# Layer 1 query and key norms: key units ahead of and around the token norm, GpSimd normalises

## The edit

The order of units is new: 32 of keys, then two of keys to one of queries until the keys run out, then the rest of the queries. After every fourth of the first 32 units one token tile is turned, its high part kept by ScalarE and its low part by VectorE. GpSimd scales the token tiles in place of VectorE. The key weights come in four loads of 512 columns, each with its own semaphore, and are split into high and low column set by column set. The query weights' load moves from ScalarE's queue to SyncE's, behind these four, and GpSimd makes their high part too, after the last token tile; TensorE waits for the token norm and the query weights' low part at the first query unit. `Norm`'s loops are cut into methods for one tile (`turn`, `keep_high`, `keep_low`, `scale_tile`, `find_moments`) with the same instructions.

```diff
+    def scale_tile(self, engine, t):
+        engine.wait_ge(self.rstd_done, t * self.SETS // TT + 1)
+        wait_for(engine, self.turned, t + 1 - self.slots)
+        engine.tensor_scalar(self.xn[:, t % self.slots, :], self.m.x[:, t, :], self.moments[:, t, 0:1], self.rstd[:, t:t + 1],
+                             ALU.subtract, ALU.mult).then_inc(self.xn_done, 1)
+
+    def keep_low(self, dve, t):
+        m, at = self.m, slice(t * P, (t + 1) * P)
+        dve.wait_ge(self.high_done, t + 1)
+        dve.tensor_tensor(m.x_low[:, :, at], self.tile(t), m.x_high[:, :, at].bitcast(F32),
+                          ALU.subtract).then_inc(self.low_done, 1)
...
-    units = [("k", g, t) for g in range(sets) for t in range(key_tiles)] + [
-        ("q", g, t) for g in range(sets) for t in range(TT)]
-    turn_at = sets * key_tiles + 8
-
-    ends = [n for n, u in enumerate(units) if n + 1 == len(units) or units[n + 1][:2] != u[:2]]
+    of_keys = [("k", g, t) for g in range(sets) for t in range(key_tiles)]
+    of_queries = [("q", g, t) for g in range(sets) for t in range(TT)]
+    units = of_keys[:RMS_FIRST]
+    while len(units) < len(of_keys) + len(of_queries):
+        n_keys = sum(kind == "k" for kind, _, _ in units)
+        n_queries = len(units) - n_keys
+        units += of_keys[n_keys:n_keys + 2] + of_queries[n_queries:n_queries + 1]
+
+    ends = sorted({unit[:2]: n for n, unit in enumerate(units)}.values())
+    key_ends = [n for n in ends if units[n][0] == "k"]
+    turn_at = key_ends[-1] + 8
+    roots_before_turn = ends.index(key_ends[-1]) + 1
+    per_tile = RMS_FIRST // TT
+    tile_after = {per_tile * (t + 1) - 1: t for t in range(TT)}
...
-                sp.dma_start(wk[:], dram["wk_all"]).then_inc(k_loaded, 16)
+                for g in range(sets):
+                    columns = slice(g * BANK, (g + 1) * BANK)
+                    sp.dma_start(wk[:, columns], dram["wk_all"][:, columns]).then_inc(k_loaded[g], 16)
+                sp.dma_start(wq[:], dram["wq_all"].rearrange("(c p) n -> p c n", p=P)).then_inc(q_loaded, 16)
                 weights.sync_first(sp)
...
 
             @block.tensor
             def _(pe):
-                norm.tensor(pe)
-                norm.ready(pe)
-                pe.wait_ge(low_done, 1)
                 for n, (kind, g, t) in enumerate(units):
+                    if kind == "k" and t == 0:
+                        pe.wait_ge(k_low_done, g + 1)
                     if (kind, g, t) == ("q", 0, 0):
-                        pe.wait_ge(low_done, 2)
+                        norm.ready(pe)
+                        pe.wait_ge(q_low_done, 1)
                     wait_for(pe, squared, n - 3)
                     columns = slice(g * BANK, (g + 1) * BANK)
                     rows = slice(t * P, (t + 1) * P)
...
                     last.then_inc(unit_ready, 1)
                     if n == turn_at:
-                        pe.wait_ge(rms_done, sets)
+                        pe.wait_ge(rms_done, roots_before_turn)
                         for half in range(2):
                             pe.transpose(turn_bank[half][:, 0:P], k_rms[:, half * P:(half + 1) * P], m.ident[:]).then_inc(turned, 1)
+                    if n in tile_after:
+                        norm.turn(pe, tile_after[n])
 
             @block.scalar
             def _(act):
-                act.dma_start(wq[:], dram["wq_all"].rearrange("(c p) n -> p c n", p=P)).then_inc(q_loaded, 16)
-                act.wait_ge(k_loaded, 16)
-                act.copy(wk_high[:], wk[:]).then_inc(high_done, 1)
-                norm.scalar(act)
-                act.wait_ge(q_loaded, 16)
-                act.copy(wq_high[:], wq[:]).then_inc(high_done, 1)
+                def split_keys(g):
+                    columns = slice(g * BANK, (g + 1) * BANK)
+                    act.wait_ge(k_loaded[g], 16)
+                    act.copy(wk_high[:, columns], wk[:, columns]).then_inc(k_high_done, 1)
+
+                split_keys(0)
+                split_keys(1)
 
                 def root(n):
                     act.wait_ge(added, ends[n] + 1)
...
                     act.wait_ge(unit_ready, n + 1)
                     wait_for(act, added, n - 3)
                     act.activation(squares[:, n % 4, :], unit_bank[n % 4][:], ACT.Square).then_inc(squared, 1)
+                    if n in tile_after:
+                        norm.keep_high(act, tile_after[n])
+                    if n in (4, 8):
+                        split_keys(n // 4 + 1)
                     if n - 2 in ends:
                         root(ends.index(n - 2))
                     if n == turn_at + 2:
...
 
             @block.vector
             def _(dve):
-                norm.vector(dve)
+                norm.find_moments(dve)
 
                 def invert(n):
                     dve.wait_ge(root_done, n + 1)
...
                     dve.wait_ge(squared, n + 1)
                     dve.tensor_reduce(sums_of(unit), squares[:, n % 4, :].rearrange("p (h d) -> p h d", h=per_set), AX_X,
                                       ALU.add).then_inc(added, 1)
+                    if n - 2 in tile_after:
+                        norm.keep_low(dve, tile_after[n - 2])
                     if n - 4 in ends:
                         invert(ends.index(n - 4))
                 invert(len(ends) - 1)
...
             def _(pool):
                 pool.memset(eps_columns[:, 0:1], RMS_EPS).then_inc(cleared, 1)
                 pool.memset(eps_columns[:, 1:2], RMS_EPS * P).then_inc(cleared, 1)
+                def split_keys(g):
+                    columns = slice(g * BANK, (g + 1) * BANK)
+                    pool.wait_ge(k_high_done, g + 1)
+                    pool.tensor_tensor(wk_low[:, columns], wk[:, columns], wk_high[:, columns].bitcast(F32),
+                                       ALU.subtract).then_inc(k_low_done, 1)
+
+                split_keys(0)
                 norm.gpsimd(pool)
-                pool.wait_ge(high_done, 1)
-                pool.tensor_tensor(wk_low[:], wk[:], wk_high[:].bitcast(F32), ALU.subtract).then_inc(low_done, 1)
-                pool.wait_ge(high_done, 2)
-                pool.tensor_tensor(wq_low[:], wq[:], wq_high[:].bitcast(F32), ALU.subtract).then_inc(low_done, 1)
+                for t in range(4):
+                    norm.scale_tile(pool, t)
+                for g in range(1, sets):
+                    split_keys(g)
+                for t in range(4, TT):
+                    norm.scale_tile(pool, t)
+                pool.wait_ge(q_loaded, 16)
+                pool.tensor_copy(wq_high[:], wq[:]).then_inc(q_high_done, 1)
+                pool.wait_ge(q_high_done, 1)
+                pool.tensor_tensor(wq_low[:], wq[:], wq_high[:].bitcast(F32), ALU.subtract).then_inc(q_low_done, 1)
 
 
 class HeadWeights:
```

More of the change, by code:

```diff
@@ L161, in tile, with find_moments @@
         return self.banks[t % 2][:, 0:D].rearrange("p (c q) -> p c q", c=DC)
-    def vector(self, dve, between=None, after=None):
+    def find_moments(self, dve):
         m = self.m
@@ L176, in vector @@
             dve.tensor_scalar(self.spread[:, at], self.moments[:, at, 1], self.EPS, None, ALU.add).then_inc(self.spread_done, 1)
+    def scale_tile(self, engine, t):
[8 more added lines that the diff above has]
+                          ALU.subtract).then_inc(self.low_done, 1)
+    def vector(self, dve, between=None, after=None):
+        self.find_moments(dve)
         if between:
             between()
[L181 to L185, removed]
         for t in range(TT):
[L188 to L191, removed]
+            self.scale_tile(dve, t)
             if self.parts and t >= 2:
-                keep_low(t - 2)
+                self.keep_low(dve, t - 2)
                 if after:
@@ L196, in vector @@
         for t in range(TT - 2 if self.parts else TT, TT):
-            keep_low(t)
+            self.keep_low(dve, t)
             if after:
@@ L214, in tensor, with turn, keep_high @@
         for t in range(TT):
[L215 to L220, removed]
+            self.turn(pe, t)
             use_tile(t - 1)
         use_tile(TT - 1)
+    def turn(self, pe, t):
+        pe.wait_ge(self.xn_done, t + 1)
+        wait_for(pe, self.kept, t - 1)
+        for c in range(DC):
+            last = pe.transpose(self.banks[t % 2][:, c * P:(c + 1) * P], self.xn[:, t % self.slots, c * P:(c + 1) * P],
+                                self.m.ident[:])
+        last.then_inc(self.turned, 1)
     def scalar(self, act, after=None):
-        m = self.m
         for t in range(TT):
[L227 to L230, removed]
+            self.keep_high(act, t)
             if after:
                 after(t)
+    def keep_high(self, act, t):
+        m = self.m
+        act.wait_ge(self.turned, t + 1)
+        for to in ([m.x_t] if self.whole else []) + ([m.x_high] if self.parts else []):
+            last = act.copy(to[:, :, t * P:(t + 1) * P], self.tile(t))
+        last.then_inc(self.high_done, 1)
+RMS_FIRST = 32
```

(8 more changed lines are left out.)

## The computation

```python
def _layernorm(x, axis=-1, eps=1e-05):
    m = jnp.mean(x, axis=axis, keepdims=True)
    v = jnp.var(x, axis=axis, keepdims=True)
    return (x - m) / jnp.sqrt(v + eps)
...
    def rmsnorm(x, g, eps=EPS):
        var = jnp.mean(jnp.square(x), axis=-1, keepdims=True)
        return x * jax.lax.rsqrt(var + eps) * g
    ...
    q = (hidden_states @ Wq).reshape(B, Sq, H, D)      # 1024 x 256 @ 256 x 2048
    k = (encoder_hidden_states @ Wk).reshape(B, Skv, H, D)   # 2048 x 128 @ 128 x 2048
    ...
    q = rmsnorm(q, gq)
    k = rmsnorm(k, gk)
...
x = x + _L1_xattn_ref(_layernorm(x, axis=-1), ctx_1024, L1_xattn_Wq, ...)
```

## Where the time went without the edit

| what | value |
|---|---|
| time, median of 3 runs | 2273.88 us (2272.43 to 2279.33) |
| the profiled execution | 2269.22 us, span 2267.4 us |
| mean granted TensorE clock over the span | 0.944 |
| TensorE busy over the span | 2038.7 us, 90% |
| last work of the stage before (VectorE, `x` added) | starts 409.70 us |
| `wk` load, issue to landing (1 MB) | 6.5 us, issued at 410.39 us |
| median landing of the 256 KB loads of `l3f_raw` | 3.9 us |
| last matmul of a query unit | starts 521.58 us |
| last root inverted | starts 523.72 us |
| VectorE sum of one unit's squares | 687 ns (keys), 689 ns (queries), median |
| ScalarE square of one unit | 599 ns, median |

### Its profile

One profiled execution on the slowest core, in us unless ns is written; L12 is line 12 of the kernel. 1 busy time (PEld: TensorE's weight loads), 2 busy tenths in 40 slices (PEclk: granted clock), 3 DMA queues, 4 the chain that ended last, 5 costly groups with the idle time before them and its releaser, 6 DMA issues. The chain is left out here.

```text
span 2267.4 us, 44864 instructions
## 1 busy us (share of the span) xinstructions
PE 2038.7 (90%) x13047; PEld 1743.7 (77%) x13047; DVE 1564.3 (69%) x4516; ACT 1255.0 (55%) x3128; POOL 725.6 (32%) x1305
## 2 busy tenths in 40 slices
PE   5698879798999996799999975999969999987998
PEld 3454457587999994479999964899859999976887
DVE  6799948676878876578888871432167888875665
ACT  4799944465766763366666610344326666653333
POOL 4433310202333330133333246544413333311221
PEclk9789989899999998889999987999979999998999
DMA  2157020201221214070000023899830000014331
GB/s 66 40 111 205 9 93 1 70 3 70 77 76 51 76 45 150 25 239 1 0 0 0 1 89 102 273 315 315 271 137 22 21 14 21 14 31 116 113 112 43
DMA packets 145272, 193.88 MB, mean 86 GB/s; under 512 B 44844, under 2 KB 113300, under 8 KB 142232
## 3 DMA queue, kind: packets, MB, share of 16 engines
q1 hardware_dynamic: 121112, 153.77, 22.6%
q0 software_dynamic: 7632, 20.85, 2.4%
q10 hardware_dynamic: 16400, 17.70, 2.3%
HBM read 170.12 MB, written 56.62 MB: 100 GB/s over the span
## 5 line engine op out<-in xcount | busy, mean ns | idle before, releaser
L1293 ACT ACTIVATE l0a_prob<-bank,l0a_shift 128x496 f32<-128x496 f32 (+1 forms) x256 | 160.7, 1154 | 2.3 <-DVE l0a_shift L1317 2.3
L2543 DVE COPY l2f_x_t<-bank 128x256 f32<-128x256 f32 x111 | 47.1, 425 | 152.4 <-PE bank L2266 152.4
L2408 POOL DMA_INDIRECT l2f_y_rows<-l2f_y,l2f_target x111 | 112.0, 1009 | 122.6 <-ACT l2f_y L2376 120.2
L724 ACT ACTIVATE l1a_prob<-l1a_masked,l1a_shift,l1a_q_scale 128x512 f32<-128x512 f32 x128 | 104.5, 817 | 75.4 <-DVE l1a_shift L782 73.3
L724 ACT ACTIVATE l3a_prob<-l3a_masked,l3a_shift 128x512 f32<-128x512 f32 x128 | 92.8, 725 | 78.2 <-DVE l3a_shift L786 75.3
L724 ACT ACTIVATE l2a_prob<-l2a_masked,l2a_shift 128x512 f32<-128x512 f32 x128 | 92.7, 724 | 78.2 <-DVE l2a_shift L786 75.4
L1293 ACT ACTIVATION_READ_ACCUMULATOR l0a_prob<-bank,l0a_shift 128x1 f32 x256 | 123.9, 885 | 0.0
L2278 PE MATMUL bank<-l2f_x_t,l2f_w 128*128 128x128 f32 x888 | 117.4, 275 | 0.4 <-DVE l2f_x_t L2543 0.4
L1284 ACT COPY l0a_prob_t<-bank 128x512 f32<-128x512 f32 x128 | 112.5, 1265 | 3.8 <-PE bank L1267 3.3
L2278 PEld LDWEIGHTS bank<-l2f_x_t,l2f_w 128*128 128x128 f32 x888 | 108.0, 192 | 0.7 <-issue 0.6
L776 DVE CUSTOM_DVE_ANT_0 l3a_masked<-bank,l3a_side 128x512 f32<-128x512 f32 x128 | 88.4, 691 | 14.5 <-issue 13.2
(11 more groups left out here) (580 smaller groups left out, 7590.2 us busy)
## 6 DMA issues: line engine op xcount, KB each, us to landing
l2f_w<-w_rows SPq DMA_DIRECT2D x111, 304.0 KB
l1a_side<-rms SPq DMA_DIRECT2D x16, 1024.0 KB, 5.0
l2f_x_rows_of<-x_slots ACTq DMA_DIRECT2D x111, 128.0 KB
w_rows<-in_l2f_w SPq DMA_DIRECT2D x4, 2048.0 KB
l2f_hots<-l2f_y_rows SPq DMA_DIRECT2D x8, 768.0 KB, 9.9
l3f_raw<-in_l3f_w SPq DMA_DIRECT2D x24, 256.0 KB, 3.9
l3f_mix<-shares SPq DMA_DIRECT2D x16, 384.0 KB, 3.7
l2f_w_rest<-in_l2f_w SPq DMA_DIRECT2D x111, 48.0 KB
```

Of the source, the lines that this page charges most:

```text
L724: act.activation(prob[:, unit, :], masked[:, unit, :], ACT.Exp, bias=shift[:, unit:unit + 1], scale=q_scale[:, slot, t:t + 1] if qk_norm e ...
L1293: last = act.activation(prob[:, at, q, first:end], score_bank[at % 2 * 2 + q][:, first:end], ACT.Exp, bias=shift[:, at, q, part:part + 1], ...
L2408: pool.indirect_dma_start(y_rows, bass.IndirectOffsetOnAxis(target[:, b:b + 1], 0), y[:, b % of.Y_SLOTS, :], None).then_inc(y_stored[b % o ...
L2543: dve.tensor_copy(x_t[:, b % 2, :], turn_bank[b % 2][:, 0:D]).then_inc(x_kept, 1)
```

## A guess before measuring

The prediction took TensorE to bound the stage once units run; 12.7 - 2.8 - 2 = about 8 us off, 2273.9 - 8 = 2266 us, between 2260 and 2273; faster by over 0.3% 0.58, within 0.3% 0.36, slower 0.06.

## Timing with the edit

The kernel needs nearly the same time, 0.37% less.

| | before | with the change |
|---|---|---|
| time, median of 19 runs each | 2272.28 us (2263.79 to 2284.88) | 2262.77 us (2255.09 to 2275.81) |
| ratio | | 0.9963, 95% interval 0.9946 to 0.9981 |
| profiled execution, its span | 2269.22 us, 2267.4 us | 2263.31 us, 2261.4 us |

The ratio stands for 8.4 us (0.0037 x 2272.28), with 4.3 to 12.3 us inside the interval; the two medians lie 9.51 us apart. So the stage is read from its own ends: from the start of that addition to the first load of the roots, the first work of the attention behind it.

A forecast was written before the change was run, and what follows sets the result against it.

The forecast's parts named there:

- The start: Ahead of the first key unit: it can start near 416.2 us instead of 428.93, 12.7 us won.
- TensorE's pace is the bound behind the start: Once units run: TensorE bounds the stage, 0.70 us a key unit, 1.4 us a query unit; its matmuls stay unchanged.
- The turns among the matmuls: Eight turns of token tiles among busy matmuls: about 0.35 us each at full clock, 2.8 us given back in all.
- The wait at the first query unit: TensorE arrives near 445 us, GpSimd's low part of the query weights is ready near 447 us: 2 us given back.
- Who scales: Ahead of the first unit: VectorE's 4.08 us scaling beside GpSimd's 4.50 us subtraction counted within the wait to be won.
- The rivals: Strongest: half clock through the first 32 units costs 16 us, time 2282 us; slower had 0.06. Milder: VectorE's inversions held up.
- VectorE's inversions are held up as the scaling was: Milder rival: GpSimd's long cast and subtraction hold up VectorE's inversions, costing some 2 to 4 us more; no chance given.

## Looking back

### Why the prediction was right, and where a step of it was not

The main cause of the outcome is the start of the units: with the change the first key unit starts 5.86 us after the last addition to `x` instead of 19.23 us, 13.4 us sooner. From there to the end of the stage TensorE works at the pace it had before and gives back 3.2 us: 1.7 us in the turns of the token tiles and 2.2 us at the first query unit (2.04 us of them idle), less some 0.6 us because the half clock at the start of the units lasted 10 matmuls in place of 13. The stage took 104.44 us instead of 114.65 us, and the median fell from 2272.28 to 2262.77 us (ratio 0.9963, 0.9946 to 0.9981). The forecast was a gain of about 8 us, 2266 us. So the stage gained 2.2 us more than forecast (0.7 us in the start, 1.1 us in the turns, the clock's 0.6 us), and the forecast counted from 2273.9 us, the median of 3 runs, where 19 runs gave 2272.28 us.

- **The start.** Forecast: 12.7 us sooner, by a quarter of the weights landing near 3.9 us after its issue and a quarter of the subtraction (1.1 us). Measured: 13.4 us; the first quarter was in by 3.2 us after its issue, cast in 0.62 us and subtracted in 1.27 us. This term held. How much of it is the units' place ahead of the token norm and how much the weights' split into quarters was not run apart. An estimate from the kernel before: GpSimd's subtraction for all key weights at once ended at 423.38 us, 13.7 us after the addition, so that with the weights in one piece the units could have started some 5.5 us sooner; the other 8 us would be the quarters'.
- **TensorE's pace is the bound behind the start.** It held: the new order of units put alone into the old kernel gave a stage of 114.72 us against 114.65 us, and the change without it, with all keys ahead of all queries, still had the gain (102.11 us, ratio 0.9947, 0.9930 to 0.9964). VectorE has more room with the mix (busy for 13.02 in place of 16.77 us of a stretch of 17), and TensorE didn't wait for that room.
- **The turns among the matmuls.** Forecast 0.35 us each, 2.8 us in all; measured about 0.21 us each, 1.7 us in all. The term was too large.
- **The wait at the first query unit.** Forecast 2 us, ended by GpSimd's low part of the query weights; measured 2.04 us, but this step failed in what ends it. The forecast took the cast of 4096 columns at the rate of 256 (16 x 0.399 = 6.4 us, put down as 6.1); it took 3.61 us, and GpSimd would have ended the wait at 1.2 us. What ended it was VectorE's low part of the last token tile, queued behind the sums of two later units and done at 448.11 us, where GpSimd was done at 447.29 us and TensorE started at 448.17 us; with that low part made two units sooner the wait was 1.21 us. That the size came out was luck: a cast taken too long and a low part left out cancelled.
- **Who scales.** The forecast read the 4.08 us scaling beside GpSimd's subtraction as part of the wait to be won and gave the move to GpSimd no term of its own. It is a condition of the gain: with the early start kept and the scaling given back to VectorE, two scalings took 3.61 and 6.37 us beside GpSimd's cast and subtraction, TensorE waited 6.44 us in one place and lost some 2 us more at the half clock behind it, and the stage took 115.02 us (ratio 0.9993, 0.9983 to 1.0004). The move alone, with the units still behind the norm, won nothing: a stage of 115.95 us, a ratio of 1.0009 (0.9999 to 1.0020). The Trainium skill, "SBUF — State Buffer", section "Who interferes with whom", says that VectorE's `tensor_scalar` can enter a mode that needs a port pair shared with GpSimd, that whoever is first has it for its whole instruction, and that `tensor_reduce` never needs it on this chip; by that rule the trace agrees, with 3.61 and 6.37 us for the scalings, each to the end of GpSimd's instruction, and 2.45 us for the four sums that ran beside the subtraction.
- **The rivals.** The clock didn't stay at half through the first 32 units: it was granted 0.50 from the first unit at 418.24 to 422 us and 0.97 in the next 12 us. That VectorE's inversions are held up as the scaling was is little tested: only one of the four for the keys met GpSimd's long work, at the end of the cast and the start of the subtraction, and it took 0.54 us like the other three.

The profiled spans differ by 6.0 us only, since code that the change leaves alone took 2.68 us longer ahead of the stage and 1.5 us longer behind it in that pair of executions. The same shift shows without the change: with only the order of units changed in the kernel before, the stage began 2.38 us later than in the kernel before itself. What makes it stays open.

### What to carry to other kernels

Work that needs nothing from a serial prologue should be ordered ahead of it and the prologue's pieces dealt out between: here the bounding engine started 13.4 us sooner and 10.2 us of them stayed, while a mix of units that only gave another engine more room was worth nothing (a stage of 114.72 us with it alone, 114.65 us without). Before moving an elementwise step, ask which engine its neighbour will block: here, of the two placements run, the slower engine for the scaling was the right one (a stage of 104.44 us against 115.02), because the faster one was held by the other's long instructions. And where an engine waits for two things, compute the end of each from the timeline; the profile's bracket names only one.

### What the runs showed of the hardware that was not expected

- VectorE's scaling of 128 x 256 values takes 0.40 us alone and up to 6.37 us beside a long instruction of GpSimd; its sums and the subtractions that read a bank beside the same instruction keep 0.69 us or less and 0.41 us.
- GpSimd takes 1.22 us for that scaling, three times VectorE's 0.40 us, and longer than its own subtraction of two tensors of this size (0.74 us). The Trainium skill, "GPSIMD Engine Reference", section "Engine selection", calls one-input work on GpSimd roughly line rate; this one-input instruction, with two operations and a value of each per partition, was not, and the measurement decides.
- GpSimd's cast of 4096 columns took 3.61 us, 0.88 ns a column, where casts of 256 took 0.399 us, 1.56 ns a column.
- The half clock at the start of the units lasted 7 to 13 matmuls in the seven traces, 10 to 12 in the four with the early start, and each such matmul costs 0.2 us more (0.43 us from start to start in place of 0.23).
